# Order of the first loads, and a PSUM copy as the source of a split, in a three-layer transformer kernel

### What does this kernel compute?

```python
q = _rope(proj(Wq, bq), e)
k = _rope(proj(Wk, bk), e)
v = proj(Wv, bv)
att = jnp.einsum('bhqd,bhkd->bhqk', q, k) / scale
att = jnp.where(causal[None, None], att, -jnp.inf)
att = jax.nn.softmax(att, axis=-1)
y = jnp.einsum('bhqk,bhkd->bhqd', att, v)
```

### What was edited?

SyncE issues the loads of chunk `c` directly behind the stores of chunk `c`, where they stood behind the stores of chunk `c + 1`; the last chunk's loads stay where they were. ScalarE copies the rotated tile into a PSUM bank (bank 1 or 7) before it makes part 0, and VectorE subtracts part 0 from that copy. For these two banks the turned tokens and the projected values have one bank each instead of two. The first score product waits for the last remainder.

```diff
+    def head(i):
+        return ps[:, 1 if i % 2 else 7, :]
...
                 for c in range(NC):
                     cols = slice(c * CH, (c + 1) * CH)
+                    sp.wait_ge(part0_kept, 2 * c + 1)
                     sp.wait_ge(part2_ready, 2 * c + 1)
...
+                    sp.wait_ge(part0_kept, 2 * c + 2)
                     sp.wait_ge(part2_ready, 2 * c + 2)
...
-                    if c:
-                        load_first(c - 1)
+                    if c < NC - 1:
+                        load_first(c)
...
                     dve.wait_ge(part0_ready, i + 1)
-                    dve.tensor_tensor(rest, rotation, parts(i)[:, 0, :], ALU.subtract).then_inc(remainder_ready, 1)
+                    dve.wait_ge(part0_kept, i + 1)
+                    dve.tensor_tensor(rest, head(i), parts(i)[:, 0, :], ALU.subtract).then_inc(remainder_ready, 1)
...
-                    act.activation(hT[:, c * CH:(c + 1) * CH], ps[:, c % 2, :], ACT.Copy,
+                    act.activation(hT[:, c * CH:(c + 1) * CH], ps[:, 0, :], ACT.Copy,
...
                         act.wait_ge(rotated, i + 1)
+                        act.activation(head(i), terms(i)[0], ACT.Copy).then_inc(part0_ready, 1)
                         if i >= PB:
                             act.wait_ge(parts_stored[i % PB], stored(i - PB))
-                        act.activation(parts(i)[:, 0, :], terms(i)[0], ACT.Copy).then_inc(part0_ready, 1)
+                        act.activation(parts(i)[:, 0, :], terms(i)[0], ACT.Copy).then_inc(part0_kept, 1)
...
-                                   ps[:, 6 + c % 2, :].rearrange("p (t h d) -> p t h d", t=TPC, h=H),
+                                   ps[:, 6, :].rearrange("p (t h d) -> p t h d", t=TPC, h=H),
...
-                        if c >= 2:
-                            pe.wait_ge(tokens_copied, c - 1)
-                        ins = pe.transpose(ps[:, c % 2, k * 128:(k + 1) * 128], hn[:, t, :], identf[:, :])
+                        if c:
+                            pe.wait_ge(tokens_copied, c)
+                        ins = pe.transpose(ps[:, 0, k * 128:(k + 1) * 128], hn[:, t, :], identf[:, :])
...
-                    if c >= 2:
-                        pe.wait_ge(values_ready, c - 1)
+                    if c:
+                        pe.wait_ge(values_ready, c)
...
+                        if s == 0 and h == 0:
+                            pe.wait_ge(remainder_ready, 2 * NC)
```

More of the change, by code:

```diff
@@ L305, in macaron_kernel @@
     remainder_ready = sem("remainder_ready")
+    part0_kept = sem("part0_kept")
     part1_ready = sem("part1_ready")
@@ L848, in _ @@
                         turn_tokens(c + 1)
-                    if c >= 2:
-                        pe.wait_ge(values_ready, c - 1)
+                    if c:
+                        pe.wait_ge(values_ready, c)
                     for k in range(TPC):
                         t = TPC * c + k
-                        ins = pe.matmul(ps[:, 6 + c % 2, k * 128:(k + 1) * 128], hT[:, t * 128:(t + 1) * 128],
+                        ins = pe.matmul(ps[:, 6, k * 128:(k + 1) * 128], hT[:, t * 128:(t + 1) * 128],
                                         w5s[:, W_V, :], start=True, stop=True)
```

### What does the profiler show before the change?

The page is one execution under the profiler, slowest core; times in us unless marked ns, Lnnn a source line. Parts: engine busy times, 40 slices in busy tenths (PEclk is TensorE's granted clock), DMA queues, the critical chain, the costliest instruction groups (busy, mean ns, idle before and its releaser), DMA issues. The chain is left out here.

```text
span 1851.2 us, 31995 instructions
## 1 busy us (share of the span) xinstructions
PE 1657.0 (90%) x11424; PEld 769.5 (42%) x11424; DVE 1356.1 (73%) x2834; ACT 1128.4 (61%) x2403; POOL 420.9 (23%) x484
## 2 busy tenths in 40 slices
PE   5999999999858947999999999879999999995885
PEld 3333333333358834333333332433333333324874
DVE  7999978897153348999898994589997899916323
ACT  5355776777735534555766678436467677783544
POOL 6113102011035625103111010331211110012552
PEclk9999999999969979999999999889999999996998
DMA  5400013200011135100202000241002100001113
GB/s 161 99 16 2 22 33 94 80 2 2 8 44 37 41 101 156 41 2 2 53 2 53 3 2 2 87 125 41 2 2 53 40 15 2 2 2 45 38 37 85
DMA packets 56571, 75.48 MB, mean 41 GB/s; under 512 B 10175, under 2 KB 47364, under 8 KB 55296
## 3 DMA queue, kind: packets, MB, share of 16 engines
q1 hardware_dynamic: 50272, 61.94, 12.7%
q0 software_dynamic: 4992, 9.40, 2.0%
q10 hardware_dynamic: 1152, 2.10, 0.3%
HBM read 52.86 MB, written 21.46 MB: 40 GB/s over the span
## 5 line engine op out<-in xcount | busy, mean ns | idle before, releaser
L816 ACT ACTIVATE probs<-ps 128x512 f32<-128x512 f32 (+3 forms) x1920 | 878.5, 543 | 456.9 <-PE ps L956 455.2
L658 DVE TENSOR_REDUCE mpart<-ps 128x1 f32<-128x512 f32 (+3 forms) x1680 | 1014.0, 666 | 111.3 <-PE ps L906 58.6
L903 PE MATMUL ps<-ka,qa 96*128 96x512 bf16 (+3 forms) x1920 | 642.3, 352 | 27.4 <-DMA ka<-ksplit 23.1
L956 PE MATMUL ps<-qa,ka 96*128 96x512 bf16 (+3 forms) x1920 | 599.6, 348 | 0.6
L969 PE MATMUL ps<-probs,vv 128*9 128x512 f32 (+3 forms) x3840 | 441.2, 531 | 13.8 <-POOL probs L765 7.6
L765 POOL TENSOR_SCALAR_AFFINE_SELECT probs<-probs 128x512 f32<-128x512 f32 x192 | 122.2, 637 | 1160.2 <-ACT probs L816 1160.0
L903 PEld LDWEIGHTS ps<-ka,qa 96*128 96x128 bf16 x1920 | 187.1, 98 | 454.5 <-DVE mpart L658 316.9
L956 PEld LDWEIGHTS ps<-qa,ka 96*128 96x128 bf16 x1920 | 180.7, 98 | 177.1 <-ACT probs L816 67.5
L1211 PE MATMUL ps<-hT,probs 128*112 128x128 f32 x1248 | 157.6, 281 | 22.1 <-ACT probs L1241 12.8
L1211 PEld LDWEIGHTS ps<-hT,probs 128*112 128x112 f32 x1248 | 146.0, 182 | 31.0 <-ACT probs L1241 15.9
L1298 DVE TENSOR_TENSOR probs<-probs,ps 112x512 f32<-112x512 f32 x78 | 53.6, 688 | 137.6 <-ACT probs L1257 62.5
(11 more groups left out here) (185 smaller groups left out, 958.9 us busy)
## 6 DMA issues: line engine op xcount, KB each, us to landing
qa<-qsplit SPq DMA_DIRECT2D x72, 96.0 KB
ka<-ksplit SPq DMA_DIRECT2D x72, 96.0 KB
qa<-qsplit SPq DMA_DIRECT2D x18, 384.0 KB
ka<-ksplit SPq DMA_DIRECT2D x18, 384.0 KB
probs<-rope SPq DMA_DIRECT2D x12, 512.0 KB, 6.5
qsplit<-arena SPq DMA_DIRECT2D x6, 384.0 KB, 3.3
ksplit<-arena SPq DMA_DIRECT2D x6, 384.0 KB, 2.7
tokens<-arena SPq DMA_DIRECT2D x2, 1040.0 KB, 3.9
```

The source lines that it names most:

```text
L658: dve.tensor_reduce(mpart[:, j % MD, h0:h0 + some, qt, kc], ps[:, bank, 0:some * w].rearrange("p (h w) -> p h w", h=some), axis=AX.X, op=A ...
L816: act.activation(probs[:, s % 2, h, 0:n], ps[:, u % SB, 0:n], ACT.Exp, scale=SCALE).then_inc(probs_ready, 1)
L903: ins = pe.matmul(dst, qa[0:KROWS, b, h0 + k, tile * 128:(tile + 1) * 128], ka[0:KROWS, b, h0 + k, kc * CH:kc * CH + n], start=True, stop= ...
L956: pe.matmul(dst, ka[0:KROWS, b, h, kt * 128:(kt + 1) * 128], qa[0:KROWS, b, h, c * CH + q0:(c + 1) * CH], start=True, stop=True).then_inc( ...
```

### How fast was the old version?

| | |
|---|---|
| median of 3 runs | 1847.57 us (1844.17 to 1856.38) |
| the profiled execution's own time | 1852.94 us |
| its span | 1851.2 us |
| PE busy | 1657.0 us (90%) |
| DVE busy | 1356.1 us (73%) |
| ACT busy | 1128.4 us (61%) |
| POOL busy | 420.9 us (23%) |
| rowmax products (L903), idle before them until a DMA of ka landed | 23.1 us in 3 times |

### What happened to the run time?

Run time stayed within half a per cent, up by 0.23%.

The changed kernel takes 1853.68 us (median of 42 runs, 1846.17 to 1864.18) against 1849.61 us of the kernel before, timed again beside it (42 runs). The ratio is 1.0023, with a 95% interval of 1.0013 to 1.0034: it is slower by about 4 us. The forecast was 1841 us and a faster kernel; the range to 1851 does not hold the time.

What follows compares the result with a forecast made beforehand. VectorE and GpSimd bound the splitting, then rowmax products wait for chunk 0. Savings of 2.7 and 1.5 us make up to 4.2 a layer; 2.2 kept, 3 x 2.2 = 6.6 of 1847.6 us: 1841 us, range 1830 to 1851.

Steps and rivals of the forecast that it cites:

- Loads before the end of the splitting: Projections opening each layer: chunk 0's loads issued some 3.5 us sooner, landing before splitting ends; VectorE's 2.7 us idle goes.
- VectorE and GpSimd kept apart by PSUM: Splitting in the projections: reading the tile from PSUM returns contended remainders from 1.55 to about 0.7 us, saving 1.5 us.
- Up to 4.2 us a layer: Start of each layer: 2.7 us of VectorE idle time and 1.5 us of splitting saved, before anything is given back.
- I keep 2.2 us a layer: Each layer: of up to 4.2 us, 2.2 stay, as SyncE's waits for landings may delay ScalarE's last tile and the guard.
- The adverse case: SyncE's queue, blocked behind landings, brings last tile, then guard, about 2.5 us later than before in every layer: 1855 us.
- The other fear: End of the splitting: ScalarE's last tile may wait for its buffer, as SyncE issues the next stores later; no separate size.

### Why was the prediction wrong?

**Main cause.** The loads of chunks 1 and 2, put behind their own stores, make SyncE sit through the landing of those stores (3.5 and 3.2 us in the first layer), and everything later in its one queue moves back. The store of the first chunk's guard (the rows of maxima that go through DRAM, and that the first score products need) is issued 2.4 us after the guard is ready (0.03 us before; means of three layers). With only chunk 0's loads moved, and everything else of the change in place, the kernel takes 1845.33 us, ratio 0.9949 (0.9931 to 0.9968), instead of 1.0023. With the order of the loads alone and no copy the ratio is 1.0047 (1.0034 to 1.0060). With the changed order kept and the first guard sent by ScalarE's queue it is 0.9957 (0.9940 to 0.9974). The Trainium skill, "DMA: Bandwidth & Descriptors", section "Anatomy of one DMA — SWDGE (gpsimd) path", says in its account of GpSimd's transfers that a semaphore wait for a transfer happens on the sequencer that issues it. For SyncE's transfers this trace agrees: the guard was ready at 52.50 us, and its store was issued at 55.16, behind such a wait and the transfers held up by it.

**Loads before the end of the splitting: right, and worth less.** The forecast said that chunk 0's loads would be issued some 3.5 us sooner and land in time, and that 2.7 us of VectorE's idle time would go. They were issued 2.6, 3.9 and 3.2 us sooner in the three layers, and TensorE's wait for them fell from 23.1 us in all to none. VectorE's idle time before the first maximum fell from 2.73, 1.99 and 1.72 us to 0.94 in each layer: 1.2 us in the mean, not 2.7. What is left is TensorE's wait for ScalarE's copy of the last values, which had been hidden behind the loads, and 1.15 us from the first rowmax product to the first maximum, as before.

**VectorE and GpSimd kept apart by PSUM: right.** Remainders beside GpSimd went from 1.55 to 0.68 us, GpSimd's additions from up to 1.72 to 1.27 us, and with the copy made but not read both stay slow. The splitting ended 0.65, 2.12 and 1.16 us sooner in the three layers, 1.3 us in the mean, where 1.5 was estimated. The Trainium skill, "GPSIMD Engine Reference", section "1. Specifications", lists the contention of GpSimd with VectorE instructions that have two inputs in SBUF; the trace agrees in both directions.

**"Up to 4.2 us a layer" for the earlier start: too large.** The first maximum came 2.52 us sooner in the mean, 1.3 us by the splitting and 1.2 us by VectorE's idle time. The forecast had taken the 2.7 us of the first layer, the longest of the three, for each layer, and had left nothing of it for ScalarE's and TensorE's work at the end of the projections.

**"I keep 2.2 us a layer": the step that failed.** The forecast named the mechanism, SyncE sitting through landings ahead of the guard, and charged 2.0 us a layer for it (4.2 less 2.2). Measured, the attention of a layer gains 2.52 us at its start and ends 2.54 us later, so 5.1 us are given back. They are, as means of three layers: 2.4 us of standing in SyncE's queue; 1.7 us from the guard's store to its load, probably because the store now follows three stores of chunk 3 (no run shows that alone); 0.5 us back, the load reaching the first score product faster; and 1.5 us after it. The last part was not in the forecast at all: TensorE idled 3.34 us and then ran at 0.50 of its clock. With TensorE kept busy through that wait, the clock stayed at 1.00 and the stretch from the first score product to the last exponential was 2.07 us a layer shorter than in the changed kernel. It is 1.5 and not 2.07 against the kernel before, as that one took 436.28 us for this stretch in its second layer, where it ran at half clock for a while further on, against 435.06 and 434.84 us in the others.

**The adverse case: the right queue, and luck in the number.** It said that later stores, blocked behind landings, would bring the last tile and then the guard about 2.5 us later than before in every layer, and the time would be 1855 us. The queue was blocked as it said. But the last tile was split sooner (1.3 us in the mean), and the first score product, which waits for the guard, came 1.07 us later. That the attention ended 2.54 us late is that delay with the half clock added, which the case had not; and 1853.68 us lies near 1855 although the kernel is slower by 4.3 us and not by three times 2.5. The other fear, that ScalarE's last tile would wait for its buffer, did not come true: in the first layer part 0 of the last tile follows the PSUM copy at once (40.65 us).

**How the parts make the whole.** The three attentions end 7.6 us late in all, and the ratio says 4.3 us (2.4 to 6.3). In the profiled execution the rest is made up in the loops over the experts' tiles, which the change does not touch: from the first to the last Silu they take 125.6 and 128.4 us before, and 128.5 and 119.3 us after. These loops vary as much between single executions, so this explains the one execution and not the ratio. By the ratios, the changed order costs 0.5 to 0.6% (1.0047 without the copy; 1.0023 less 0.9963 with it) and the copy gives 0.2 to 0.4% back. By the traces the order costs 8.5 us with the copy (changed kernel against copy alone, 0.46%), which fits. The copy's own gain is not explained: the attention shows 0.84 us of some 7, and a kernel that makes the copy and doesn't read it lies between (0.9980, 0.9956 to 1.0004). A like gap stands in all six kernels that make the copy: the ratio gives each a time 3 to 6 us lower than the ends of its three attentions account for, and the kernel with the order alone, which makes no copy, one 3 us higher. Where this comes from stays open.

### What carries over to other kernels?

A load that follows its own stores in one queue makes that queue wait for a landing, and the price is paid by whatever stands later in it: ask which transfer is next needed by an engine, here 12 KB of guard rows, and what lies ahead of it at that moment. Move only the transfer whose wait was seen. By the traces, moving chunk 0's loads beside the copy let the three attentions end 6.7 us sooner than before, against 0.8 us with the copy alone (the ratios, 0.9949 and 0.9963, do not separate the two), and the same move for chunks 1 and 2, for which nobody waited, took the gain away. Where a shift makes TensorE stand idle for microseconds, read the granted clock behind the wait: a half clock there can cost as much again.

### What did the hardware show that was not expected?

- A wait of 3.34 us on TensorE cost about 2 us more behind it, as products of 512 columns took 0.59 to 0.63 us instead of 0.38. After a wait of 1.35 us in the kernel with the guard on ScalarE's queue the next product took 0.38 us. The length of the wait does not settle it: with the new order of loads and no copy, TensorE waited 3.12 us in the third layer and the clock stayed at 1.00, and 2.02 us in the second with 0.63 behind it.
- In the first layer it took 2.23 us from the guard's store of 12 KB to its load in the kernel before, where SyncE had issued nothing for 2.7 us, and 3.68 us right behind three stores of the same queue. From ScalarE's queue, issued 2.64 us sooner and so at another moment of the traffic, it took 2.93 us. The Trainium skill, "DMA: Bandwidth & Descriptors", section "Issuing engines are not separate DMA queues", says that a second issuing engine only saves the sequencer's time to initiate the transfer, usually small beside the transfer itself. Here 2.64 us were saved, not of initiating this transfer but of standing behind others and their landings, and that settled the outcome.
- The same loop over 39 expert tiles, fed by indirect transfers, took between 118.8 and 128.9 us in the profiled executions of the eight kernels, none of which changes it. That is more than the whole effect of this change, so only the repeated timings and the positions within the attention could be compared.
